# Another order of work on the five engines of an image-and-text transformer block

## The chip, the cores and the metric

The kernel runs on all 8 cores of one Trainium2 chip, two dies of four cores. Each core takes 8 of the 64 images and works by itself. The metric is the device time of the slowest core in microseconds, the median of the runs.

## What is computed

Every image is cut into 196 patches of 768 numbers, projected to 192, and joined with a class token and 77 text tokens: 274 tokens. Then one attention block, whose weights come from three rounds of Sinkhorn scaling in place of a softmax, with 12 heads of 16, and one feed-forward block of width 768. The reference, cut to what matters:

```python
h = concat([cls, patches @ W + b, txt])                     # 274 x 192
x = layernorm(h)
q, k, v = heads(x @ Wq + bq), heads(x @ Wk + bk), heads(x @ Wv + bv)
s = q @ k.T / 4                                             # 12 heads, 274 x 274
for _ in range(3):
    u = u + log_mu - logsumexp(s + u[:, None] + v_[None, :], axis=-1)
    v_ = v_ + log_mu - logsumexp(s + u[:, None] + v_[None, :], axis=-2)
ctx = exp(s + u[:, None] + v_[None, :]) * n @ v
h = h + (ln_g * normalise(ctx @ Wo + bo + x) + ln_b)
h = h + gelu(layernorm(h) @ W0.T + b0) @ W1.T + b1
```

## The kernel before

A software pipeline over the 8 images of a core. There is no scheduler at run time: each engine's instruction stream is written out by a function one_pass(it), called for every pass it, and a job whose image lies outside 0 to 7 is left out. In one pass an engine does jobs of several images: some of image it (the end of the block), some of it + 1, it + 2 and it + 3. The engines wait for one another by semaphores only, and each works its own stream in order, so the order in one_pass decides what stands behind a wait.

The jobs on the matmul engine (PE), named as in the table PE_PASS:

- Score tiles. An image has 27 (9 for each group of 4 heads), each 128 x 274, and they are computed three times: S0 (function score_tile with FIRST, for the row sums), S1 (COLUMNS) and S2 (PLAN). Each tile goes to one of four PSUM banks, score0 to score3, used in a ring. For S0 and S1 the vector engine (DVE) takes each row's maximum (max_tile, line 1072), and the scalar engine (ACT) then the exp with its sum (exp_tile, line 931), which frees the bank. For S2 ACT does the exp alone (PL).
- L and M turn the logarithms of the sums (turn_logs), which SyncE (SP) then copies to the extra rows of q_stack and k_stack (store_logs) that the next tiles read.
- H4, H5, H6 and C (half_sum and context, line 643) are sums over PL and G with 32 columns, T4, T5, T6 (turn, lines 656 and 658) turn their results.
- W_0 to W_2: output projection (out_proj, line 717). X_0, X_1: turn_h2, line 725. G_0 to G_5: ffn_up, line 743, then gelu on ACT. O_0 to O_2: ffn_down, line 754, 128, 128 and 18 rows, then ffn_out on DVE.
- E_0, E_1: patch projection (embed, line 769). N_0, N_1: turn_hn, line 725. QK_0 to QK_2: project, line 789. V_0 to V_2: values, line 809, and 815 for V_2.

All jobs but the tiles share four other PSUM banks, work0 to work3. Class Schedule counts through PE_PASS to say which bank each job has:

```python
for it in self.passes:
    for kind, indices, ahead in PE_PASS:
        ...
            places[name, it + ahead] = (len(places) % n, len(places) // n)
```

DVE has, beside the maxima, the layer norms of the attention output and of h2 (output_statistics, residual, residual_add, residual_statistics, normalise), the sums and splits behind W, E, N, X, QK, V and O, and the weights between half sums. GpSimd (POOL) takes inverse roots (rstd), adds residuals (residuals, line 573) and the output bias into h2b_sb (add_output_bias, line 558), for which ffn_out waits. SP issues the loads and stores. The prediction speaks of four stages of a pass: the columns stage (from the end of C_2, the last half sum, to G_0), the feed-forward stage (to the first S2 tile), the plan stage (to the last S2 tile) and the half-sum stage.

Of the kernel before, what the change touches and what calls it, by code (L numbers as in the profile page):

```python
# [17 lines left out]
E = 192  # L31
H = 12
D = E // H
S = 274
# [40 lines left out]
def column_of(k):  # L75
# [5 lines left out]

PE_PASS = (
    ("T6", range(1, 2), 0), ("H6", range(2, 3), 0), ("C", range(1, 2), 0), ("T6", range(2, 3), 0),
    ("L", None, 1), ("S0", range(0, 4), 2), ("V", range(1, 2), 2), ("C", range(2, 3), 0),
    ("S0", range(4, 6), 2), ("V", range(2, 3), 2), ("W", range(0, 1), 0), ("S1", range(0, 3), 1),
    ("W", range(1, 2), 0), ("S1", range(3, 4), 1), ("W", range(2, 3), 0), ("S1", range(4, 7), 1),
    ("E", range(0, 1), 3), ("S1", range(7, 11), 1), ("E", range(1, 2), 3),
    ("S1", range(11, 24), 1), ("X", range(0, 2), 0), ("S1", range(24, 27), 1),
    ("S0", range(6, 7), 2), ("G", range(0, 4), 0), ("S0", range(7, 11), 2), ("M", None, 1),  # L90
    ("G", range(4, 6), 0), ("N", range(0, 2), 3), ("O", range(0, 1), 0), ("S2", range(0, 4), 1),
    ("O", range(1, 2), 0), ("S2", range(4, 8), 1), ("O", range(2, 3), 0), ("S2", range(8, 12), 1),
    ("QK", range(0, 1), 3), ("S2", range(12, 14), 1), ("QK", range(1, 2), 3),
    ("S2", range(14, 17), 1), ("H4", range(0, 1), 1), ("S2", range(17, 21), 1),
    ("QK", range(2, 3), 3), ("S2", range(21, 23), 1), ("T4", range(0, 1), 1),
    ("S2", range(23, 24), 1), ("V", range(0, 1), 3), ("S2", range(24, 26), 1),
    ("H4", range(1, 2), 1), ("S2", range(26, 27), 1), ("H5", range(0, 1), 1),
    ("S0", range(11, 15), 2), ("T4", range(1, 2), 1), ("H4", range(2, 3), 1),
    ("H5", range(1, 2), 1), ("S0", range(15, 16), 2), ("T4", range(2, 3), 1),
    ("S0", range(16, 19), 2), ("T5", range(0, 1), 1), ("H5", range(2, 3), 1),  # L100
    ("S0", range(19, 23), 2), ("T5", range(1, 2), 1), ("H6", range(0, 1), 1),
    ("S0", range(23, 26), 2), ("T5", range(2, 3), 1), ("S0", range(26, 27), 2),
    ("T6", range(0, 1), 1), ("H6", range(1, 2), 1), ("C", range(0, 1), 1),
)

AHEAD, BEHIND = 4, 0

class Schedule:

    def __init__(self, B):
# [1415 lines left out]
```

## Time and profile before

| | us |
|---|---|
| median of 3 runs (665.22 to 667.6) | 667.04 |
| the profiled execution, slowest core | 666.5 |
| its fastest core | 657.0 |
| PE, DVE, ACT, POOL busy | 567.3, 405.1, 397.4, 105.0 |

The profile is of one execution, of core 5. Times are from the start of the span. PE stands for matmuls, PEld for weight loads, PEclk for the granted clock of the matmul engine as a share of full speed. A chain row names the work or the wait that the end of the execution was waiting for at that time.

### The profile page before, as it was taken

To read this page: it belongs to the slowest core of one execution; us is meant where nothing else is said; L and a number is where in the kernel's file an instruction comes from. 1 tells how busy PE (TensorE), PEld (TensorE's weight loads), DVE (VectorE), ACT (ScalarE), POOL (GpSimd) and SP (SyncE) were. 2 spreads that over 40 slices of the span, in tenths; PEclk is the share of its full clock that TensorE was granted. 3 is DMA by queue.
4 is the path that set the end of the run, shared out by engine and by line. 5 is a ranking of instruction groups with operands and counts; after the bars stand their busy time and mean duration, and the time that the engine had idled before them with its cause. 6 is when DMAs were issued, how large, how long until landed. Compare 5 with 4: busy or idle time off the path is not lost.

```text
span 666.5 us, 14761 instructions; the slowest of 8 cores (657.0 to 666.5 us)
## 1 busy us (share of the span) xinstructions
PE 567.3 (85%) x5312; PEld 370.2 (56%) x5312; DVE 405.1 (61%) x1456; ACT 397.4 (60%) x1523; POOL 105.0 (16%) x156
## 2 busy tenths in 40 slices
PE   3456587897999799988999799979997899789947
PEld 3445243454765577566756576548653665355426
DVE  4626766869566955688367927694658515661250
ACT  1012666667776667756785858576766677377202
POOL 2305806901200120001100210012001000010020
PEclk9657575998899959995799769985998589969988
DMA  5431210111012100300011101100020000000000
GB/s 131 124 84 58 64 37 6 43 42 38 5 46 53 37 4 16 81 25 16 19 49 36 37 6 50 48 0 2 23 74 2 2 14 2 3 1 15 2 0 14
DMA packets 29257, 21.83 MB, mean 33 GB/s; under 512 B 4969, under 2 KB 27650, under 8 KB 29186
## 3 DMA queue, kind: packets, MB, share of 16 engines
q1 hardware_dynamic: 29186, 20.90, 11.4%
q8 instruction: 43, 0.70, 0.4%
q14 instruction: 28, 0.23, 0.1%
HBM read 8.25 MB, written 1.68 MB: 15 GB/s over the span
## 4 chain that ended last, share of the span: by engine, by line
PE 64%; DVE 12%; issue 10%; ACT 6%; SPq 4%; DMA 2%; POOL 1%; POOLq 0%; DVEq 0%; ACTq 0%
PE work L643 18%; PE score L633 10%; PE work L743 9%; PE work L754 8%; PE work L769 5%; DVE neg_c L1072 4%; PE work L717 3%; ACT G L931 3%; PE work L789 3%; PE work L656 2%; PE work L658 2%; ACT score L931 1%; PE work L809 1%; PE score L629 1%; DVE h_sb L1254 1%
## 5 line engine op out<-in xcount | busy, mean ns | idle before, releaser
L931 ACT ACTIVATE score<-score,neg_r 128x274 f32<-128x274 f32 x216 | 99.6, 463 | 64.7 <-DVE neg_r L1072 63.9
L931 ACT ACTIVATE G<-score,neg_c 128x274 f32<-128x274 f32 x216 | 103.5, 491 | 44.5 <-DVE neg_c L1072 44.4
L1072 DVE TENSOR_REDUCE neg_r<-score 128x1 f32<-128x274 f32 x216 | 82.7, 434 | 47.3 <-PE score L633 46.1
L633 PE MATMUL score<-k_stack,q_stack 96*128 96x274 bf16 (+1 forms) x384 | 85.0, 311 | 19.2 <-DMA k_stack<-qk_parts 10.8
L931 ACT ACTIVATE PL<-score 128x274 f32<-128x274 f32 x216 | 83.1, 411 | 20.7 <-PE score L633 14.3
L1072 DVE TENSOR_REDUCE neg_c<-score 128x1 f32<-128x274 f32 x216 | 83.1, 430 | 6.8 <-PE score L633 5.5
L633 PE MATMUL score<-q_stack,k_stack 99*128 99x274 bf16 x192 | 52.1, 326 | 29.9 <-ACT G L931 28.2
L643 PE MATMUL work<-PL,w_a 128*32 128x274 f32 x1152 | 76.9, 400 | 0.0
L633 PEld LDWEIGHTS score<-k_stack,q_stack 96*128 96x128 bf16 (+1 forms) x384 | 33.0, 103 | 61.7 <-issue 22.3
L547 POOL TENSOR_TENSOR rstd_b<-mv_b,minus_half 128x3 f32<-128x3 f32 x8 | 7.0, 871 | 371.2 <-DVE mv_b L1214 371.2
L754 PE MATMUL work<-w_sb,gT 128*128 128x192 f32 (+1 forms) x288 | 61.5, 372 | 1.8 <-ACT gT L985 1.2
L1285 DVE TENSOR_TENSOR out_sb<-work,h2b_sb 128x192 f32<-128x192 f32 (+1 forms) x24 | 8.5, 354 | 83.5 <-PE work L754 83.5
L754 PEld LDWEIGHTS work<-w_sb,gT 128*128 128x128 f32 (+1 forms) x288 | 48.6, 190 | 9.9 <-ACT gT L985 2.5
L769 PE MATMUL work<-tok_w_sb,x_sb 128*128 128x192 f32 (+1 forms) x192 | 40.7, 372 | 11.0 <-DMA h_sb<-in_cls 11.0
L633 PEld LDWEIGHTS score<-q_stack,k_stack 99*128 99x128 bf16 x192 | 17.5, 100 | 56.4 <-ACT G L931 50.5
L931 ACT ACTIVATION_READ_ACCUMULATOR PL<-score 128x1 f32 x216 | 47.5, 220 | 0.0
L643 PEld LDWEIGHTS work<-PL,w_a 128*32 128x32 f32 x1152 | 33.0, 111 | 23.6 <-issue 4.0
L931 ACT ACTIVATION_READ_ACCUMULATOR score<-score,neg_r 128x1 f32 x216 | 44.4, 206 | 0.0
L931 ACT ACTIVATION_READ_ACCUMULATOR G<-score,neg_c 128x1 f32 x216 | 44.3, 205 | 0.0
L985 ACT ACTIVATE gT<-work,b_sb 128x274 f32<-128x274 f32 x48 | 22.8, 490 | 34.1 <-PE work L743 34.0
L769 PEld LDWEIGHTS work<-tok_w_sb,x_sb 128*128 128x128 f32 (+1 forms) x192 | 35.1, 197 | 14.1 <-issue 11.5
L958 ACT ACTIVATE sums<-work 128x274 f32<-128x274 f32 x48 | 19.4, 404 | 38.7 <-PE work L643 38.7
(158 smaller groups left out, 1024.5 us busy)
## 6 DMA issues: line engine op xcount, KB each, us to landing
x_sb<-in_x SPq DMA_DIRECT2D x8, 588.0 KB, 3.9
q_stack<-qk_parts SPq DMA_DIRECT2D x48, 72.0 KB, 2.6
k_stack<-qk_parts SPq DMA_DIRECT2D x48, 72.0 KB, 2.6
k_stack<-qk_parts SPq DMA_DIRECT2D x48, 36.0 KB, 2.0
q_stack<-qk_parts SPq DMA_DIRECT2D x48, 36.0 KB, 2.0
out_tokens<-out_sb SPq DMA_DIRECT2D x8, 192.0 KB
tok_w_sb<-in_tok_w SPq DMA_DIRECT2D x1, 576.0 KB
gT<-in_w_fc SPq DMA_DIRECT2D x1, 576.0 KB, 12.4
```

Source lines behind the costliest of these rows:

```text
L633: last = nc.tensor.matmul(score[ring][:, 0:S], still[:, h, P * c:P * c + P], move[:, h, 0:S], start=True, stop=True)
L643: last = nc.tensor.matmul(bank[32 * j:32 * j + 32, 0:S], weights(i), matrix[:, k, :], start=(c == 0), stop=(c == 2))
L656: nc.tensor.transpose(bank[:, P * c:P * c + P], rows[:, g, P * c:P * c + P], ident[:])
L717: last = nc.tensor.matmul(bank[0:ROWS[t], 0:E], ctxT[:, g, P * t:P * t + ROWS[t]], wo_sb[:, g, :], start=(g == 0), stop=(g == GROUPS - 1))
L743: last = nc.tensor.matmul(bank[:, 0:S], w0_part[w][:, half, P * c:P * c + P], h2T_part[t][:, half, :], start=(i == 0), stop=(i == len(PROD ...
L754: last = nc.tensor.matmul(bank[0:ROWS[t], 0:E], gT[:, c, P * t:P * t + ROWS[t]], w1_sb[:, c, :], start=(c == 0), stop=(c == HC - 1))
L769: last = nc.tensor.matmul(bank[0:rows, 0:E], x_sb[:, c, P * t:P * t + rows], tok_w_sb[:, c, :], start=(c == 0), stop=(c == KC - 1))
L789: last = nc.tensor.matmul(bank[:, 0:S], wqk_part[w][:, half, b, :], hnT_part[t][:, half, :], start=(i == 0), stop=(i == len(PRODUCTS) - 1))
L931: nc.scalar.activation(dst, score[ring][:, 0:S], ACT.Exp, accum_out=total[:, col:col + 1], **bias).then_inc(score_free[ring], 1)
L958: nc.scalar.activation(dst, bank[0:dst.shape[0], 0:S], ACT.Copy)\
L985: nc.scalar.activation(gT[:, c, :], bank[:, 0:S], ACT.Gelu_apprx_tanh, bias=b0_sb[:, c:c + 1]).then_inc(freed(job, n), 1)
L1072: nc.vector.tensor_reduce((neg_r, neg_c)[phase][:, col:col + 1], tile[:, 0:S], op=ALU.max, axis=AX_X, negate=True).then_inc(max_ready[phas ...
```

## The change

The jobs, their instructions and operands stay as they are. The tables and the one_pass functions of all five engines are written in another order. The core of the diff (the ranges of the tiles and the rest of each function are left out):

```diff
 PE_PASS = (
-    ("T6", range(1, 2), 0), ("H6", range(2, 3), 0), ("C", range(1, 2), 0), ("T6", range(2, 3), 0),
...
+    ("S0", range(24, 26), 2), ("T6", range(0, 1), 1), ("T5", range(2, 3), 1),
...
-AHEAD, BEHIND = 4, 0
+AHEAD, BEHIND = 53, 0
...
-                rstd("b", mv_b, rstd_b, it)
-                add_output_bias(it)
-                rstd("c", mv_c, rstd_c, it)
-                rstd("f", mv_f, rstd_f, it + 3)
-                residuals(it + 3)
+                residuals(it + 52)
+                add_output_bias(it + 49)
+                rstd("b", mv_b, rstd_b, it + 50)
+                rstd("c", mv_c, rstd_c, it + 50)
+                rstd("f", mv_f, rstd_f, it + 53)
...
-                store_logs("L", 0, it + 1, q_stack, L_ROW)
-                load_x(it + 4)
-                store_logs("M", 1, it + 1, k_stack, M_ROW)
-                load_txt(it + 4)
-                store_out(it)
-                stack_parts(it + 3, 0)
-                stack_parts(it + 3, 1)
+                stack_parts(it + 35, 1)
+                load_x(it + 37)
+                store_logs("M", 1, it + 34, k_stack, M_ROW)
+                store_out(it + 32)
+                load_txt(it + 37)
+                stack_parts(it + 36, 0)
+                store_logs("L", 0, it + 35, q_stack, L_ROW)
```

The large offsets only shift which call of one_pass makes which job: each engine's stream is a sequence by itself, so what counts is the order within it. The start of a pass was moved too (it now begins two tiles before the end of S0), and image numbers are one higher for the same job. What moved between tiles on PE: E_0 from behind S1 tile 6 to behind 14, E_1 from behind 10 to behind 18; O_2 from the S2 tiles into the S1 tiles of the next image, behind tile 20; V_0 from the S2 tiles to behind S0 tile 3; V_1 from behind S0 tile 3 into the S1 tiles, behind 24; V_2 from behind S0 tile 5 to behind tile 8, between G_5 and O_0; N_0 and N_1 from before O_0 to behind it. DVE and ACT follow: their steps of these jobs are moved to like places.

PE between the first patch projection and the turning of h2, before (line 769 is E_0 and E_1, score<-q_stack,k_stack are S1 tiles, line 725 is X_0):

```order
L769 MATMUL work<-tok_w_sb,x_sb 128x192 x6
L633 MATMUL score<-q_stack,k_stack 128x274
L629 MATMUL score<-q_stack,k_stack 32x274 x4
L633 MATMUL score<-q_stack,k_stack 128x274 x2
L769 MATMUL work<-tok_w_sb,x_sb 68x192 x6
L633 MATMUL score<-q_stack,k_stack 128x274 x6
L629 MATMUL score<-q_stack,k_stack 32x274 x4
L633 MATMUL score<-q_stack,k_stack 128x274 x6
L725 MATMUL work<-ident,y_sb 96x128 x2
```

and the same stretch in the change, whose line numbers are 13 lower on PE (756 is embed, 620 and 616 the tiles, 741 is ffn_down, 712 the turn):

```order
L756 MATMUL work<-tok_w_sb,x_sb 128x192 x6
L620 MATMUL score<-q_stack,k_stack 128x274 x2
L616 MATMUL score<-q_stack,k_stack 32x274 x4
L620 MATMUL score<-q_stack,k_stack 128x274
L756 MATMUL work<-tok_w_sb,x_sb 68x192 x6
L620 MATMUL score<-q_stack,k_stack 128x274 x2
L741 MATMUL work<-w_sb,gT 18x192 x6
L620 MATMUL score<-q_stack,k_stack 128x274
L620 MATMUL score<-k_stack,q_stack 128x274
L620 MATMUL score<-q_stack,k_stack 128x274
L712 MATMUL work<-ident,y_sb 96x128 x2
```

Thirteen tiles between E_1 and X_0 have become six (one of them S0's), with O_2 among them.

PE from O_0 on, before (754 is O_0, O_1 and O_2, score<-k_stack,q_stack are S2 tiles, 789 is QK_0):

```order
L754 MATMUL work<-w_sb,gT 128x192 x6
L633 MATMUL score<-k_stack,q_stack 128x274 x4
L754 MATMUL work<-w_sb,gT 128x192 x6
L633 MATMUL score<-k_stack,q_stack 128x274 x4
L754 MATMUL work<-w_sb,gT 18x192 x6
L629 MATMUL score<-k_stack,q_stack 32x274 x4
L633 MATMUL score<-k_stack,q_stack 128x274 x3
L789 MATMUL work<-hnT_high,wqk_high 128x274 x2
```

and in the change, from V_2 (802) over O_0 and the turns of hn (712):

```order
L802 MATMUL work<-wv_sb,hnT_rest 32x192 x8
L620 MATMUL score<-k_stack,q_stack 128x274
L741 MATMUL work<-w_sb,gT 128x192 x6
L620 MATMUL score<-k_stack,q_stack 128x274
L712 MATMUL work<-ident,hn_sb 96x128 x2
L712 MATMUL work<-ident,hn_sb 96x18
L712 MATMUL work<-ident,hn_sb 96x128 x2
L712 MATMUL work<-ident,hn_sb 96x18
L620 MATMUL score<-k_stack,q_stack 128x274 x3
L741 MATMUL work<-w_sb,gT 128x192 x6
L620 MATMUL score<-k_stack,q_stack 128x274 x4
L776 MATMUL work<-hnT_high,wqk_high 128x274 x2
```

The hn turns have gone behind O_0, V_2 has come before it, and only one ffn_down stands among the first S2 tiles.

## Rows read from the trace of the kernel before

**Rows 1.** The page's head: span and the range of the cores.

```profile
span 666.5 us, 14761 instructions; the slowest of 8 cores (657.0 to 666.5 us)
```

**Rows 2.** The chain of waits, core 5: start, length, what (W_0 of four images).

```profile
149.10 1.17 PE work L717 x6
...
217.05 1.17 PE work L717 x6
...
503.71 1.17 PE work L717 x6
...
573.46 1.24 PE work L717 x6
```

**Rows 3.** Busy time by stretch, core 5: one pass, then its four stages.

```profile
core 5: us, PE busy (x) PEld busy (x) DVE busy (x) ACT busy (x) POOL busy (x), PEclk, DMA share, GB/s
292.84:364.50 71.66, 67.76 (x665) 45.53 (x665) 47.98 (x182) 49.25 (x190) 7.17 (x9) 0.86 0.12 33
...
287.54:307.51 19.97, 16.07 (x107) 10.08 (x105) 18.23 (x63) 14.79 (x60) 3.25 (x4) 0.88 0.10 31
307.51:323.33 15.82, 15.82 (x65) 13.44 (x65) 6.27 (x33) 9.75 (x28) 3.93 (x5) 0.50 0.02 6
323.33:337.34 14.01, 14.01 (x147) 10.16 (x148) 9.49 (x31) 10.76 (x54) 0.00 (x0) 1.00 0.05 17
337.34:359.20 21.86, 21.86 (x356) 11.85 (x349) 13.99 (x56) 13.95 (x52) 0.00 (x0) 1.00 0.25 65
```

**Rows 4.** The same view in slices of 2.24 us around the low clock.

```profile
299.56:301.80 2.24, 1.17 (x7) 0.39 (x7) 2.20 (x10) 2.24 (x10) 1.12 (x2) 1.00 0.43 172
301.80:304.04 2.24, 1.07 (x4) 0.30 (x3) 2.21 (x11) 1.61 (x8) 0.86 (x1) 0.74 0.00 0
...
321.96:324.20 2.24, 2.24 (x13) 1.96 (x12) 0.73 (x3) 1.01 (x6) 0.00 (x0) 0.69 0.01 4
```

**Rows 5.** Timeline of DVE and ACT in the next columns stage: start, length, what.

```profile
370.67 1.87 DVE L1072 TENSOR_REDUCE neg_c<-score 128x1 f32<-128x274 f32 x5
372.45 0.86 DVE L1208 BATCH_NORM_STATS2 stats_b<-h_sb 128x6 f32<-128x192 f32 x3
...
371.12 0.49 ACT L931 ACTIVATE G<-score,neg_c 128x274 f32<-128x274 f32 x1 [0.74 <-DVE neg_c L1072]
```

**Rows 6.** The chain of one pass: G, O_0, O_1, O_2, V_1, V_2.

```profile
307.51 5.54 PE work L743 x24
...
319.20 4.14 PE work L754 x12
...
323.87 1.95 PE work L754 x12
...
326.29 1.70 PE work L754 x10
...
357.05 0.64 PE work L809 x6
...
359.56 0.79 PE work L815 x16
```

**Rows 7.** The chain in the pass of image 0: two G jobs at full clock.

```profile
174.50 1.75 PE work L743 x12
```

**Rows 8.** Busy time by stretch on core 4: two passes, W_0 to W_0.

```profile
211.90:280.01 68.11, 63.85 (x665) 42.04 (x665) 47.95 (x182) 49.01 (x191) 7.17 (x9) 0.92 0.13 35
280.01:351.63 71.62, 67.73 (x666) 45.50 (x665) 47.92 (x182) 49.11 (x191) 7.18 (x9) 0.86 0.12 33
```

**Rows 9.** Timeline: an exp of the plan stage, v_sb on DVE, POOL's sums.

```profile
328.91 0.39 ACT L931 ACTIVATE PL<-score 128x274 f32<-128x274 f32 x1
...
360.42 0.35 DVE L1371 TENSOR_TENSOR v_sb<-work,bv_sb 128x192 f32<-128x192 f32 x1
...
316.21 1.56 POOL L573 TENSOR_TENSOR hn_bo<-hn_sb,bo_sb 128x384 f32<-128x384 f32 x2 [5.78 <-DVE hn_sb L1270]
...
299.15 1.53 POOL L558 TENSOR_TENSOR h2b_sb<-h_sb,b_sb 128x384 f32<-128x384 f32 x2 [3.07 <-DVE h_sb L1254]
```

More of the change, by code:

```diff
@@ new lines, in one_pass @@
+                ffn_down(it, 2)
+                score_tile(it + 2, COLUMNS, 21)
+                score_tile(it + 3, FIRST, 5)
+                score_tile(it + 2, COLUMNS, 22)
+                turn_h2(it + 1, 0)
+                score_tile(it + 2, COLUMNS, 23)
+                turn_h2(it + 1, 1)
+                score_tile(it + 2, COLUMNS, 24)
+                values(it + 3, 1)
+                for k in range(25, TILES):
+                    score_tile(it + 2, COLUMNS, k)
+                ffn_up(it + 1, 0)
@@ L913, in _ @@
+                h6(it + 2, 0)
+                h5(it + 2, 2)
+                for k in range(22, 24):
+                    score_tile(it + 3, FIRST, k)
+                t5(it + 2, 1)
             for it in schedule.passes:
@@ new lines, in one_pass @@
+                output_statistics(it + 1)
+                for k in range(11, 15):
+                    max_tile(it + 2, COLUMNS, k)
+                residual(it + 1)
+                for k in range(15, 17):
+                    max_tile(it + 2, COLUMNS, k)
+                embed(it + 4, 0)
+                residual_add(it + 1)
+                max_tile(it + 2, COLUMNS, 17)
+                residual_statistics(it + 1)
+                max_tile(it + 2, COLUMNS, 18)
+                embed(it + 4, 1)
@@ new lines, in one_pass @@
+                for k in range(19, 21):
+                    max_tile(it + 2, COLUMNS, k)
+                normalise(it + 1, h2_sb, y_sb, mv_c, rstd_c, "c", h2n_ready)
+                max_tile(it + 2, COLUMNS, 21)
+                max_tile(it + 3, FIRST, 5)
+                max_tile(it + 2, COLUMNS, 22)
+                ffn_out(it, 2)
+                for k in range(23, 25):
+                    max_tile(it + 2, COLUMNS, k)
+                h2_low(it + 1, 0)
+                h2_low(it + 1, 1)
@@ new lines, in one_pass @@
+                ffn_out(it + 1, 0)
+                hn_low(it + 4, 0)
+                kappa_weights(it + 2)
+                hn_low(it + 4, 1)
+                first_half_weights(it + 2, 0)
+                take_qk(it + 4, 0)
+                split_qk(it + 4, 0)
+                ffn_out(it + 1, 1)
+                first_half_weights(it + 2, 1)
+                take_qk(it + 4, 1)
+                t4(it + 2, 0)
+                split_qk(it + 4, 1)
+                for k in range(11, 13):
+                    max_tile(it + 3, FIRST, k)
```

422 lines of the change are left out of this document (199 added, 223 removed).

## The prediction

> **What bounds the kernel now.** First the spans of the cores [rows 1]: 657.0 to 666.5 us; I read the slowest, core 5. Its 666.5 us and the median of 667.04 us of the three runs are the same within 0.1%, so I sum against 666.5 and take the result as the time.
>
> Then the chain of waits, which gives the passes [rows 2]: the first output projection (W_0, line 717) of images 0, 1, 5 and 6 starts at 149.10, 217.05, 503.71 and 573.46. So the span is 149.1 of head, a pass of 67.95, four passes of (503.71 - 217.05)/4 = 71.67, one of 69.75, and 93.0 for image 7 and the tail. The four like passes are where a new order counts most.
>
> One such pass in stages [rows 3]: columns 19.97, feed-forward 15.82, plan 14.01, half sums 21.86, together 71.66. PE is busy without a break in the last three. In the columns stage it is not: busy 16.07 of 19.97, while DVE is busy 18.23. What is late there is DVE, which lays the 27 maxima (five in 1.87) between the layer-norm steps (three stats 0.86, and more), and ACT waits 0.74 for a maximum before its next exp [rows 5]. Score tiles go through a ring of four banks, so PE stands until that exp frees one.
>
> What follows is dearer than the stall. The granted clock [rows 4] is 1.00 at 299.56, 0.74 in the slice to 304.04, 0.50 after, and only in the slice from 321.96 does it climb (0.69). So about 20 us after the thin stretch run at the lower level, 1.2 GHz, the whole feed-forward stage with them (0.50 in [rows 3]). There 24 matmuls of line 743 take 5.54 [rows 6], 0.231 each; at the upper level 12 take 1.75 [rows 7], 0.146 each. What that costs in sum is shown by core 4 [rows 8]: two passes of the same work, 68.11 at a mean clock of 0.92 and 71.62 at 0.86. The share at half clock is 16% of 68.11 = 10.9 in one, 28% of 71.62 = 20.1 in the other: 3.5 us for 9.2 us of low clock, 0.38 per us.
>
> **The change, stage by stage.** No instruction is added or removed.
>
> Columns stage. PE gets O_2 and V_1 into it and loses V_2, which stood in front of the first projections; the tile S0_5 changes places inside it. DVE bounds the stage, so its own sum decides: ffn_out 2 comes (0.35) and the v_sb addition of V_2 goes (0.35), both about the size of that job in [rows 9]; one maximum goes (0.37). So 19.97 - 0.4 = 19.6. O_2 and V_1 cost nothing there, because PE has 19.97 - 16.07 = 3.9 idle and takes in 2.05 + 0.64 - 0.79 = 1.9. Without that cover they would cost these 1.9.
>
> Feed-forward stage. V_2 comes in: 0.79 at full clock [rows 6], at most twice that at half. At half clock throughout the stage is 15.82 + 1.6 = 17.4. N_0 and N_1 now stand behind O_0.
>
> Plan stage. O_2 leaves: ten matmuls in 1.70 [rows 6] and two more at the same 0.17, so 2.05; V_0 leaves: six in 0.65, like V_1's 0.64. 14.01 - 2.7 = 11.3 for PE. Now ACT is as late: 27 exps and two copies of the same size, 0.39 each [rows 9], are 11.3 as well, with DVE's weights between. I take 11.6.
>
> Half-sum stage. V_1 (0.64) leaves, V_0 (0.65) takes its place: 21.9.
>
> GpSimd. add_output_bias moves behind residuals, so h2b waits for both pairs of residual sums after hn is normalised, 1.56 each, then takes its own 1.53 [rows 9]: 4.6 us. ffn_out 0 waits for it on DVE, and behind it in DVE's queue stand hn_low 0, kappa_weights, hn_low 1 and the first weights, and for hn_low waits PE's QK_0. From the normalising to QK_0 PE has O_0 (1.95 or more), both N turns, three tiles and O_1 (1.95), over 5 us, so I set 0.2 inside the 11.6. If O_0 and O_1 ran earlier than that, up to 1 us a pass would show. On SyncE the output store now stands behind the M rows and in front of the text load; nothing on the chain waits for either.
>
> **The clock** is the term that the trace of before bounds and does not settle. Bounds by rows: the low stretch lasts as before (no gain), or vanishes (20.1 x 0.38 = 7.6 per pass). For a shorter one: E_0 moves from behind tile 6 to behind tile 14, E_1 from behind 10 to behind 18, and O_2 stands behind 20, so the run of bare tiles between E_1 and turn_h2, 13 tiles in which the clock fell, is cut in pieces; and O_0 follows G_5 with no hn turn between. Against it: the seven tiles from W_2 to E_0 now stand bare, and between O_2 and turn_h2 three more while DVE does the second layer norm, so the clock may fall just later; and the longest run of G is three jobs, not four. I take 7 us less low stretch, nearest to the short case of core 4: 7 x 0.38 = 2.7, of the feed-forward stage. 17.4 - 2.7 = 14.7.
>
> A pass: 19.6 + 14.7 + 11.6 + 21.9 = 67.8, 3.9 below 71.67. For four passes 15.4. The pass of 67.95 had the short low stretch already, and gets the moves alone at part clock: 1.5. The pass of 69.75 and the last one have fewer jobs to lay in: 2 each. Head and tail as before. 666.5 - 15.4 - 1.5 - 4 = 645.6, say 646.
>
> The Trainium skill (Perfetto Trace Analysis, section Identifying the Most-Contended Engine) says that matmul busy time is a poor measure of how near TensorE is to its limit. Read as a floor, the busy 67.76 of 71.66 would leave 3.9 a pass at most. Core 4 agrees with the page: the same 665 matmuls are 63.85 busy in one pass and 67.73 in the next.
>
> **Rivals.**
> 1. *The clock stays up.* Condition: no thin stretch is long enough any more. In the feed-forward stage turns and tiles are 15.82 - 36 x 0.231 - 4.14 = 3.4 at half clock, so 1.7; with G 36 x 0.146 = 5.3, O_0 1.95 and V_2 0.79 that is 9.7 for PE, as much as ACT's busy 9.75 there [rows 3], which follows it: 10.5. A pass is 63.6, 8.1 less. Total: 4 x 8.1 + 4.4 for the pass of 67.95 + 6.2 for that of 69.75 + 4 for the last = 47 less, 620. For: E_0, E_1 and O_2 lie 4 tiles apart at most. Against: the two bare places named above.
> 2. *The low stretch lasts as long as now.* Only the moves are left: 19.6 + 17.4 + 11.6 + 21.9 = 70.5, 1.2 a pass, 4.8 + 1.5 + 4 = 10 less: 656. For: every pass of core 5 but the first shows it.
> 3. *Slower.* The clock falls before G and rises only in the plan stage, since the three G, the M turn, the V_2 fragments and the hn turns each break the dense run. Then O_1 runs at half clock (4.14 for twelve in place of 1.95 [rows 6]) and QK_0 too (six matmuls like V_1's 0.64, so some 0.8 more): 70.5 + 3.0 = 73.5 a pass. 4 x 1.8 + 5.5 for the pass of 67.95 - 2 for the last = 11 more: 677. It decides from a low stretch 3 us longer than now, where 1.2 of gain is used up at 0.38 per us.
> 4. *It does nothing that shows.* The waits move and the ACT chain of the plan stage takes what PE is spared (11.3 against 11.3, any wait adds): 663 to 670.
> 5. Dense work on all cores brings a clock limit that holds in every stage: 677 or more. For it nothing: the granted clock is 1.00 for the 35.9 us of the two last stages [rows 3], in which PE never rests. The Trainium skill (TensorE: Matmul & The Clock Gate, Part 1) states such a limit, 13/16 of the clock, once three cores of a die run dense matmuls; no stretch here shows it.
>
> **How the numbers follow.** Forecast 0.44 (its own range 636 to 654); clock up 0.14; low as long 0.21; slower 0.13; nothing 0.06; limit 0.02. Predicted 646. The range goes from 613 (clock up, less the 7 that my stage sums may be off) to 668, which leaves out most of the slower case and of the limit, and a sliver below. Faster by over 0.5%, which is about what a measurement of this kernel can tell from no change (under 663.7): 0.44 + 0.14 + 0.20 = 0.78. Within 0.5%: 0.08. Slower: 0.14.
>
> **What would show it.** In the profile after: passes of some 68 us between the first W rows; DVE busy over 90% of the columns stage, of 19 to 20 us; O_2 (the 18-row line 741 matmuls) inside it with no wait of DVE behind; plan stage under 12.5 with ACT's waits for PE nearly gone; low stretches of 10 to 14 us. The prediction is wrong in its clock term if these last 20 or none, and in its structure if the columns stage is over 21 or PE waits for hnT_low or for PL in the plan stage.

## The result, and the profile after

Forecast were 646 and a gain of 21. The measured time lies in the range 613 to 668, on the side forecast, but the gain is a third of the forecast one.

The page of after has a new slowest core, core 3, and PE's busy row has a hole that no page of a steady kernel should have:

```profile
span 656.8 us, 14752 instructions; the slowest of 8 cores (645.1 to 656.8 us)
...
PE   3366679982099999999999999999999899889957
...
PEclk9676577995559996999689999997899789979988
```

Each digit is 16.4 us. The 2 and the 0 are the tenth and eleventh slice, 148 to 181 us; PE stands still in them from 153.4 to 180.3. To find what the rest does, I take the starts of the first W job of each image, in the chain of waits of core 3 (line 704 of after is 717 of before), and the start of image 0's from the timeline of PE:

```profile
135.30 1.21 PE L704 MATMUL work<-wo_sb,ctxT 128*128 128x192 f32 x6
```

```profile
232.39 1.16 PE work L704 x6
...
301.28 1.13 PE work L704 x6
...
370.00 1.21 PE work L704 x6
...
433.53 1.21 PE work L704 x6
...
502.49 1.13 PE work L704 x6
...
565.76 1.24 PE work L704 x6
```

Beside [rows 2] that is the whole balance of the two profiled executions (span before 666.5, after 656.8):

| stretch | before, core 5 | after, core 3 | change | forecast |
|---|---|---|---|---|
| head, to W_0 of image 0 | 149.1 | 135.3 | -13.8 | 0 |
| pass of image 0 | 67.95 | 97.1 | +29.1 | -1.5 |
| five passes, images 1 to 5 (before 573.46 - 217.05) | 356.4 | 333.4 | -23.0 | -17.4 |
| image 6's pass, image 7, tail | 93.0 | 91.0 | -2.0 | -2 |
| sum | 666.5 | 656.8 | -9.7 | -21 |

So the steady passes gained more than forecast, and one pass lost 29 that the forecast did not know of. Two passes of after, first W to first W, and then the stages of each. The first runs 301.28 to 370.00, the second 370.00 to 433.53. Here a stage begins at the first W, so these four rows run to G_0, to the first S2 tile, to the last S2 tile, to the next W; PEclk is the mean granted clock (1.00 is 2.4 GHz, 0.50 is 1.2):

```profile
core 3: us, PE busy (x) PEld busy (x) DVE busy (x) ACT busy (x) POOL busy (x), PEclk, DMA share, GB/s
301.28:370.00 68.72, 66.62 (x665) 44.65 (x665) 48.07 (x182) 49.11 (x190) 7.12 (x9) 0.90 0.12 34
370.00:433.53 63.53, 61.03 (x665) 39.83 (x665) 47.93 (x182) 48.61 (x190) 7.15 (x9) 1.00 0.13 38
...
301.28:318.92 17.64, 15.78 (x101) 10.48 (x100) 17.11 (x60) 13.23 (x53) 1.71 (x2) 0.98 0.15 44
318.92:334.32 15.40, 15.40 (x82) 12.98 (x83) 6.97 (x32) 9.58 (x25) 5.42 (x7) 0.58 0.07 20
334.32:347.31 12.99, 12.83 (x134) 8.51 (x138) 7.44 (x30) 11.64 (x59) 0.00 (x0) 1.00 0.01 2
347.31:370.00 22.69, 22.60 (x358) 12.68 (x351) 16.56 (x63) 14.67 (x56) 0.00 (x0) 1.00 0.20 54
...
387.61:397.55 9.94, 9.69 (x82) 8.18 (x83) 6.77 (x31) 9.07 (x27) 4.75 (x6) 1.00 0.08 23
```

and a pass of before cut in the same way (core 5, first W at 288.60), of which [rows 3] had the stages from the end of C_2 on:

```profile
288.60:307.20 18.60, 14.70 (x89) 9.30 (x85) 17.01 (x60) 13.79 (x55) 3.25 (x4) 0.88 0.11 33
307.20:323.10 15.90, 15.90 (x65) 13.60 (x66) 6.58 (x34) 10.06 (x29) 3.93 (x5) 0.50 0.02 6
323.10:337.30 14.20, 14.20 (x147) 10.31 (x149) 9.45 (x31) 10.72 (x54) 0.00 (x0) 0.99 0.05 17
```

Columns 18.60 to 17.64, plan 14.20 to 12.99, half sums 23.00 to 22.69; the feed-forward stage is 15.90 before, and 15.40 or 9.94 after: it is the low clock or its absence that makes passes of 68.7 or of 63.5. A mean clock of 0.90 over 68.72 us means 20%, 13.7 us, at the lower level, where before had 28% of 71.66, 20.1 us. Of the four full passes on core 3 (images 1 to 4) three have such a stretch, at 68.7 to 69.0 us and a mean clock of 0.90, and one, 63.53, has none. The pass of image 5, which has fewer jobs, stands at 63.27 with 0.92, 10 us low, where before had 69.75 with 0.80, 28 us low.

**The hole.** What PE waits for, over the whole of core 3 (total, times, longest), names one wait that before does not have:

```profile
PE work L730 <- POOL b_sb L525: 26.8, 1, 26.8
PE score L620 <- ACT G L932: 14.2, 44, 1.4
```

Line 730 is the G jobs. The first one of image 0 waits until GpSimd has made the feed-forward weights ready: scale_up(0), scale_up(1) and scale_down multiply the weights in SBUF by factors and split them into a high and a low part, once for the launch. Both kernels do this in GpSimd's one_pass in two halves, the first with the residuals of image 1, the second with those of image 2; the diff moves residuals to the top of one_pass and leaves the two ifs at its end. So the halves, which stood right behind residuals, now stand behind the three inverse roots, and GpSimd takes its queue in order. The timeline of GpSimd in after:

```profile
141.88 0.88 POOL L534 TENSOR_TENSOR rstd_b<-mv_b,minus_half 128x3 f32<-128x3 f32 x1 [24.64 <-DVE mv_b L1219]
147.99 0.85 POOL L534 TENSOR_TENSOR rstd_c<-mv_c,minus_half 128x3 f32<-128x3 f32 x1 [5.23 <-DVE mv_c L1219]
155.40 0.85 POOL L534 TENSOR_TENSOR rstd_f<-mv_f,minus_half 128x3 f32<-128x3 f32 x1 [6.56 <-DVE mv_f L1219]
156.20 0.41 POOL L502 MEMSET out_sb<- 96x384 f32 x1
...
179.84 0.40 POOL L525 TENSOR_SCALAR b_sb<-b_sb,coef_out 128x48 f32<-128x48 f32 x1
```

It stood idle for 24.64 us in front of rstd b of image 0, then for 5.2 and 6.6 more, and only then began 24.0 us of work (156.20 to 180.24) for which it had had time. In the kernel before (core 5) the same work ran from 109.70 to 134.24, ahead of these roots, and its first G started at 167.7 with no wait for it. Its timeline of GpSimd, first and last instruction of the second half and then the roots of image 0 and image 3:

```profile
109.70 0.41 POOL L515 MEMSET out_sb<- 96x384 f32 x1
...
133.84 0.40 POOL L538 TENSOR_SCALAR b_sb<-b_sb,coef_out 128x48 f32<-128x48 f32 x1
155.71 0.88 POOL L547 TENSOR_TENSOR rstd_b<-mv_b,minus_half 128x3 f32<-128x3 f32 x1 [21.47 <-DVE mv_b L1214]
...
162.68 0.86 POOL L547 TENSOR_TENSOR rstd_c<-mv_c,minus_half 128x3 f32<-128x3 f32 x1 [1.58 <-DVE mv_c L1214]
169.99 0.85 POOL L547 TENSOR_TENSOR rstd_f<-mv_f,minus_half 128x3 f32<-128x3 f32 x1 [6.45 <-DVE mv_f L1214]
```

The first half went the same way, from 59.6 to 81.6 before to 92.3 to 114.0 after.

The pass of image 0 lost more than the wait. Outside the hole PE ran some 17 us of it at the lower clock (mean 0.93 over its first 18.1 us, 0.86 over its last 52.1), where before had 10.9 (0.92 over 67.95). At 0.38 per us that is some 2.4 more.

### The profile page after: what moved, and what is told of

It reads as the page before. It is cut to its first block, busy times and chain, and to the rows that moved or that the text cites. A ratio compares the mean times of both kernels' runs of the same rounds, so it can differ in the third digit from the quotient of the medians.

```text
span 656.8 us, 14752 instructions; the slowest of 8 cores (645.1 to 656.8 us)
## 1 busy us (share of the span) xinstructions
PE 553.4 (84%) x5312; PEld 361.6 (55%) x5312; DVE 398.3 (61%) x1456; ACT 395.1 (60%) x1523; POOL 103.5 (16%) x156
## 4 chain that ended last, share of the span: by engine, by line
PE 53%; DVE 9%; ACT 8%; issue 2%; POOL 0%; DVEq 0%; ACTq 0%; POOLq 0%
PE work L630 19%; PE work L730 8%; PE score L620 7%; PE work L741 7%; ACT PL L932 4%; DVE neg_c L1077 4%; PE work L704 3%; PE work L643 3%; ACT G L932 2%; PE work L645 2%; DVE stats_b L1213 1%; PE score L616 1%; PE work L802 1%; PE work L776 1%; DVE y_sb L1246 1%
## 5 line engine op out<-in xcount | busy, mean ns | idle before, releaser
L1077 DVE TENSOR_REDUCE neg_r<-score 128x1 f32<-128x274 f32 x216 | 87.1, 435 | 79.2 <-PE score L620 65.6
L620 PE MATMUL score<-k_stack,q_stack 96*128 96x274 bf16 (+1 forms) x384 | 88.0, 304 | 19.2 <-DMA k_stack<-qk_parts 8.7
L620 PE MATMUL score<-q_stack,k_stack 99*128 99x274 bf16 x192 | 50.4, 304 | 15.7 <-ACT G L932 12.8
L620 PEld LDWEIGHTS score<-k_stack,q_stack 96*128 96x128 bf16 (+1 forms) x384 | 30.9, 100 | 57.6 <-issue 15.3
L741 PE MATMUL work<-w_sb,gT 128*128 128x192 f32 (+1 forms) x288 | 58.9, 362 | 1.2 <-issue 0.6
L730 PE MATMUL work<-h2T_high,w_high 96*128 96x274 f32 x96 | 30.2, 409 | 28.1 <-POOL b_sb L525 26.8
L986 ACT ACTIVATE gT<-work,b_sb 128x274 f32<-128x274 f32 x48 | 22.5, 489 | 52.2 <-PE work L730 52.1
L741 PEld LDWEIGHTS work<-w_sb,gT 128*128 128x128 f32 (+1 forms) x288 | 46.0, 180 | 10.6 <-issue 4.7
L932 ACT ACTIVATION_READ_ACCUMULATOR PL<-score 128x1 f32 x216 | 50.1, 232 | 0.0
L756 PE MATMUL work<-tok_w_sb,x_sb 128*128 128x192 f32 (+1 forms) x192 | 39.1, 362 | 9.8 <-DMA h_sb<-in_cls 9.8
L620 PEld LDWEIGHTS score<-q_stack,k_stack 99*128 99x128 bf16 x192 | 18.1, 98 | 43.5 <-ACT G L932 32.5
L730 PEld LDWEIGHTS work<-h2T_high,w_high 96*128 96x128 f32 x96 | 22.1, 277 | 30.9 <-POOL b_sb L525 27.1
```

The costliest lines, as they stand in the source:

```text
L620: last = nc.tensor.matmul(score[ring][:, 0:S], still[:, h, P * c:P * c + P], move[:, h, 0:S], start=True, stop=True)
L730: last = nc.tensor.matmul(bank[:, 0:S], w0_part[w][:, half, P * c:P * c + P], h2T_part[t][:, half, :], start=(i == 0), stop=(i == len(PROD ...
L741: last = nc.tensor.matmul(bank[0:ROWS[t], 0:E], gT[:, c, P * t:P * t + ROWS[t]], w1_sb[:, c, :], start=(c == 0), stop=(c == HC - 1))
L756: last = nc.tensor.matmul(bank[0:rows, 0:E], x_sb[:, c, P * t:P * t + rows], tok_w_sb[:, c, :], start=(c == 0), stop=(c == KC - 1))
L932: nc.scalar.activation(dst, score[ring][:, 0:S], ACT.Exp, accum_out=total[:, col:col + 1], **bias).then_inc(score_free[ring], 1)
L986: nc.scalar.activation(gT[:, c, :], bank[:, 0:S], ACT.Gelu_apprx_tanh, bias=b0_sb[:, c:c + 1]).then_inc(freed(job, n), 1)
```

## The experiments

Theory: the late second half is a one-off stall of 26.8 us, and the rest of the new order brings what the stages say, with the clock as its largest term. Rivals: the stall covers something else that is late too; the head of after is early just because the preparation is late; the passes owe their gain to the order and not to the clock.

### Both halves of the preparation first

```diff
                 residuals(it + 52)
+                if it + 52 == 1: mix_factors(); scale_up(0)
+                if it + 52 == 2: scale_up(1); scale_down()
                 add_output_bias(it + 49)
                 rstd("b", mv_b, rstd_b, it + 50)
...
                 rstd("f", mv_f, rstd_f, it + 53)
-                if it + 52 == 1: mix_factors(); scale_up(0)
-                if it + 52 == 2: scale_up(1); scale_down()
```

> The changed kernel with one edit: both halves of the feed-forward weight preparation on GpSimd stand directly behind residuals of their image, as in the kernel before, and no longer behind the inverse roots (rstd b, c, f). Theory, late preparation: in the changed kernel the first G job waited 26.8 us for b_sb, in the one pass from image 0 to image 1 (97.1 us, against 67.95 before). With the second preparation run early, that pass is some 69 us and nothing else changes: 658.8 - 26.8 = 632, between 626 and 637. Rival, a stall that hides behind another: something else is late in that pass too (the score ring, the low clock), and the time falls by under 10, to 649 or more. Rival, the head pays: the changed kernel starts W_0 of image 0 at 135.3 and not at 149.1 because GpSimd's preparation no longer stands ahead of rstd f of image 2; then W_0 goes back to some 145 to 149 and the time is 640 to 646.

Measured 637.3 (four runs), ratio to before 0.9554 (0.9503 to 0.9604), against 0.9894 of the changed kernel. On core 3 the pass of image 0 fell from 97.1 to 70.8, so the stall is gone in full. But the first W starts at 142.5 in place of 135.3; over the eight cores the middle one is 142.4 here, 136.4 in after, 144.0 in before. So the gain of the head has three parts. Of the 13.8 in the table above, 6.2 are the choice of the cores (core 5 of before starts late, core 3 of after early). Of the 7.6 that the middle core gains, some 6 belong to the late preparation, and the new order by itself gives 1.6, from one profile each. Theory and the third rival both hold: the time lies between the numbers of the two.

### Only the second half first

```diff
                 residuals(it + 52)
+                if it + 52 == 2: scale_up(1); scale_down()
...
                 if it + 52 == 1: mix_factors(); scale_up(0)
-                if it + 52 == 2: scale_up(1); scale_down()
```

> The changed kernel with only the second half of the weight preparation moved ahead of the inverse roots; the first half stays behind rstd f of image 2. Theory, late preparation: the second half then runs right behind residuals of image 2, which ended at 117.2, takes 24.0 and ends at 141.3, just before rstd b of image 0 is wanted (141.9). So the stall goes as in the kernel with both moved: 632, at most 636. Rival, the first half matters by itself: 5 us or more above the kernel with both moved, since rstd b or the first W and X jobs come later. Rival, the head pays for early preparation: this kernel is then faster than the one with both moved, by up to 10.

623.9 in two runs, ratio 0.9354 (0.9284 to 0.9424). The second half ends just before rstd b of image 0 is wanted, as worked out: that one waited 1.17 us and ran at 143.72. The first W starts at 136.4 on the middle core, as in after, and the pass of image 0 is 69.8 on core 3. The third mechanism of the expectation, early preparation costs the head, holds, but it is not all: the head gives 6 of the 13 us against the kernel with both halves first (637.3). The rest is in the passes, where fewer have a low stretch. Why they are fewer the runs do not show. The same kernel in more runs:

> The changed kernel with only the second half of the weight preparation ahead of the inverse roots, once more and in more rounds, for an interval: two runs gave 624. Beside it stands the kernel with the repeated products, 620 in five. Theory: 621 to 627; in the single cores one to three of five steady passes have a low stretch and are 65.6 to 69.3 long, the others 63.1 to 63.6. Rival: the two runs were lucky and the median is 630 or more, near the 639 of the kernel with both preparations first, so that the place of the first half did not matter.

Ratio 0.9388 (0.9333 to 0.9443), five runs from 621.8 to 629.7. In its profile single cores have one or two long passes (65.5 to 69.3) of the four full ones, and the first W starts between 136.0 and 142.5. Both differ from core to core, and the slowest of eight sets the time.

### What an early preparation costs the head

In the kernel with both halves first the second half runs beside the half sums of image 0. Its timeline on core 3, first GpSimd, then VectorE, then ScalarE:

```profile
116.84 3.44 POOL L518 TENSOR_TENSOR w_low<-gT,w_high 96x1536 fp32r<-96x1536 f32 x1
```

```profile
116.69 0.22 DVE L1171 RECIPROCAL recip<-work 128x12 f32<-128x12 f32 x1
116.95 3.35 DVE L1175 TENSOR_TENSOR w_b<-recip,inv_kappa 128x12 f32<-128x12 f32 x1
```

```profile
120.69 0.47 ACT L932 ACTIVATE score<-score,neg_r 128x274 f32<-128x274 f32 x1 [4.82 <-DVE neg_r L1077]
```

A product of 12 columns, 0.17 to 0.21 elsewhere, took 3.35 and ended at 120.30, with GpSimd's subtraction (120.28). The maxima behind it came late, ScalarE stood 4.82, PE 1.9. Every other core has the same sight with one small VectorE instruction: w_b 3.35 on core 5, w_a with 4 columns 3.25 on core 7 and 1.71 on the others, each ending within 0.05 of GpSimd's subtraction. The kernel before has it too (core 5: w_b 1.95, both ending at 129.6). I cut GpSimd's two large instructions into two halves by three slices of 256 columns:

```diff
-                scaled(pool.tensor_copy(high[:], w0_raw))
-                scaled(nc.gpsimd.tensor_tensor(low[:], w0_raw, high[:].bitcast(F32), ALU.subtract))
+                for h, s in cuts:
+                    scaled(pool.tensor_copy(high[:, h, s], w0_raw[:, h, s]))
+                for h, s in cuts:
+                    scaled(nc.gpsimd.tensor_tensor(low[:, h, s], w0_raw[:, h, s],
+                                                   high[:, h, s].bitcast(F32), ALU.subtract))
```

> The kernel with both preparations first, with GpSimd's two large instructions of the second half (the cast to w_high, 1.46 us, and the subtraction to w_low, 3.44) cut into six pieces of 256 columns each; same values. In the kernel with both preparations first a VectorE instruction that reads and writes SBUF alone, w_b of 128x12, took 3.35 us in place of 0.2: it began at 116.95 and ended at 120.30, and GpSimd's subtraction ran from 116.84 to 120.28; ScalarE then waited 4.8 and TensorE 1.9. Theory, the two engines exclude each other from SBUF for a whole instruction: with pieces of 0.6 us the longest VectorE instruction of this kind there is under 1.2, and the first W job starts 2 to 4 earlier than 142.5 (the middle core of both kernels). Rival, w_b was slow for another reason, as a late operand: an instruction of 2 us or more is still there, and W starts where it did. The whole time moves by the same 2 to 4 at most, which the low stretches of the single passes (5.4 each) may cover.

GpSimd now takes longer (the six subtractions 5.05 in place of 3.44) and disturbs less. Timeline of core 3, the longest instruction of VectorE in the stretch last:

```profile
118.45 5.05 POOL L521 TENSOR_TENSOR w_low<-gT,w_high 96x256 fp32r<-96x256 f32 x6
```

```profile
120.41 0.90 DVE L1373 TENSOR_TENSOR qk_parts<-qk_r,qk_parts 128x274 bf16<-128x274 f32 x1
```

The product w_b itself meets the cast here and takes 0.17 on core 3; on five other cores it meets a piece of the subtraction and takes 0.81. The longest is the 0.90 above, 0.45 where GpSimd is idle. The first W starts at 139.9 on the middle core, 2.5 earlier than 142.4 (4.3 on core 3, nothing on core 0): the theory of whole-instruction exclusion holds, and it explains some 40% of the 6 us that the head pays. Where the rest goes stays open. The profiled run took 627.3. The Trainium skill (SBUF — State Buffer, section Who interferes with whom) says that a VectorE instruction with two SBUF inputs and a GpSimd instruction that reads SBUF exclude each other, and that whichever comes second waits for the whole of the first. The trace agrees: started 0.11 after, ended 0.02 after.

### The late half in the kernel before

```diff
                 rstd("b", mv_b, rstd_b, it)
-                add_output_bias(it)
+                if it != 0: add_output_bias(it)
                 rstd("c", mv_c, rstd_c, it)
                 rstd("f", mv_f, rstd_f, it + 3)
+                if it == 0: scale_up(1); scale_down(); add_output_bias(0)
                 residuals(it + 3)
...
-                if it + 3 == 2: scale_up(1); scale_down()
```

> The kernel before with one edit: the second half of the weight preparation stands behind rstd b, c of image 0 and f of image 3, as in the changed kernel, and ahead of the bias of image 0; every other order is that of before. Theory, late preparation: rstd f of image 3 ran at 170.0, so the 24 us of work end at 195 in place of 134, and the first G job, which started at 167.7, starts at some 195: 27 us more, 690 to 697. Rival: what stands on GpSimd at that place is covered by other work or given back in the next passes, and the time stays within 5 us of the kernel before.

688.8, ratio 1.0326 (1.0253 to 1.0399): 22 us slower by this edit alone. The stall is the same one, in the waits of PE and in the pass of image 0 (core 1):

```profile
PE work L745 <- POOL b_sb L538: 26.9, 1, 26.9
```

```profile
145.80:240.40 94.60, 63.72 (x669) 41.54 (x665) 48.12 (x182) 49.10 (x191) 29.20 (x32) 0.80 0.09 25
240.40:308.20 67.80, 63.64 (x669) 41.96 (x665) 47.97 (x182) 49.01 (x191) 7.20 (x9) 0.92 0.13 35
```

That pass is 94.6 in place of 67.9, 26.7 more. The time grew by 5 less than that, and I had not counted why. On core 1 the head is 1.8 shorter (W_0 of image 0 at 145.8, 147.6 in before), and the pass behind the stall, in the second row, is 67.8 at a mean clock of 0.92, where before has 71.6 at 0.86, 3.8 more. All other passes are equal.

### The clock: filling the thin stage

PE rests in the columns stage (17.64 less 15.78 above). I had each wide score tile of that stage, from number 5 on, multiplied twice into its own bank, the same values over themselves:

```diff
-                    last = nc.tensor.matmul(score[ring][:, 0:S], still[:, h, P * c:P * c + P],
-                                            move[:, h, 0:S], start=True, stop=True)
+                    for _ in range(2 if phase == COLUMNS and k >= 5 else 1):
+                        last = nc.tensor.matmul(score[ring][:, 0:S], still[:, h, P * c:P * c + P],
+                                                move[:, h, 0:S], start=True, stop=True)
```

> The kernel with both preparations first, and in the columns stage every wide score tile from number 5 on is multiplied twice into its own bank (the second product overwrites the first with the same values): 19 or so matmuls of 0.12 us more in a stage in which TensorE has some 3.9 us idle. It adds work and computes the same. Theory, the clock falls in the thin columns stretch because TensorE rests there: with less rest the granted clock stays at 1.00, every pass is some 63.5 us as the passes without a low stretch were in the changed kernel, in place of 66.7 in the mean, and the time is 16 to 20 below that of the kernel with both preparations first: 610 to 618. Rival, the low stretch comes whatever TensorE does in the columns stage: the clock rows are the same, the time is equal or up to 10 more (1 to 2 us of matmuls a pass).

Measured 623.1 (four runs), ratio 0.9342 (0.9276 to 0.9407), against 637.3 without the repeats: 14 less for 19 matmuls more in each pass. The passes of images 1 to 4 are 63.5 to 63.9 on every core, as the theory says. The time is above its 610 to 618, as the pass of image 0 keeps a low stretch (70.7 on most cores, mean clock 0.88 on core 1). With the other find added:

> Both things that helped together: only the second half of the weight preparation moved ahead of the inverse roots, and each wide score tile of the columns stage from number 5 on multiplied twice into its own bank (same values). Theory, the parts add: the first W job starts at some 137 (142.5 and 137.1 were read without and with the first half left late), and each of the five steady passes is 63.5 with no low stretch. 623.2 of the kernel with both preparations first and the repeats, less 5.4 of head: 618, between 615 and 621. Rival, the repeats only shift which passes have the low stretch: equal to the kernel without repeats, 624 or more.

619.9 in six runs (614.8 to 622.2), ratio 0.9311 (0.9269 to 0.9352): **faster than both kernels of this case**, 46 us under before by the ratio. Two of its passes on core 5 and the stages of one, cut as above:

```profile
137.90:201.40 63.50, 60.66 (x672) 40.13 (x672) 47.66 (x181) 48.68 (x190) 12.03 (x17) 1.00 0.12 33
...
328.50:392.40 63.90, 62.52 (x684) 41.14 (x684) 48.02 (x183) 48.67 (x190) 7.16 (x9) 1.00 0.13 37
```

```profile
328.50:346.60 18.10, 17.21 (x118) 11.76 (x119) 16.99 (x60) 13.37 (x53) 1.71 (x2) 1.00 0.14 42
346.60:356.40 9.80, 9.69 (x81) 8.20 (x82) 6.78 (x31) 8.92 (x25) 4.73 (x6) 1.00 0.09 25
356.40:369.39 12.99, 12.84 (x131) 8.58 (x134) 7.62 (x30) 11.64 (x59) 0.72 (x2) 1.00 0.02 6
```

The columns stage pays 0.5 (18.10 against 17.61 to 17.64), the feed-forward stage keeps 9.8. Even the pass of image 0, which had a low stretch in the kernels so far, has none. Against the kernel without repeats in its two sets of runs (0.9354 and 0.9388) the gain is 0.4 to 0.8%, and the intervals overlap, so it is not shown as a gain in time. The repeats are not free either: the pass of image 6 is 62.2 here and 57.9 to 59.8 there.

More of the same, three products in the stages of images 1, 6 and 7:

> As the kernel with the second preparation first and the repeats, but for the columns stages that have least other work (images 1, 6 and 7) the tiles are multiplied three times. Theory, rest of TensorE in the columns stage is what lets the clock fall: the low stretch of 10 to 17 us in the pass of image 0 and the 10 to 13 us in the last two passes shrink or go; at 0.39 per us that is 4 to 9 less: 609 to 614. Rival, these low stretches come from the missing feed-forward and embed work elsewhere in those passes, or the third product lengthens a stage that maxima bound: no change within 2, or some 3 more.

620.5, ratio 0.9325 (0.9270 to 0.9379): no gain, the rival. The pass of image 6 fell from 62.2 to between 59.7 and 61.0, but that of image 5 grew by up to 2, and the pass of image 0 was 64.2 on five cores and 68.5 to 71.4 on three. The start of the first W alone does not decide which: 141.1 went with 64.2, 139.5 with 68.5 on one core and 71.4 on another.

And the same repeats in the kernel before:

> The kernel before with one edit: each wide score tile of the columns stage from number 5 on is multiplied twice into its own bank (same values). Theory, the 20.5 us of low clock in each pass of the kernel before follow the rest of TensorE in the columns stage and cost 0.38 per us: without them a steady pass is 71.7 - 7.8 = 64, and the time is 666.5 - 5 x 7.8 = 628, between 624 and 640. Rival, the new order of work itself, and not the clock, is what makes the passes of the changed kernel shorter: the passes stay over 70 and the time within 5 of 666.5.

665.9, ratio 1.0010 (0.9945 to 1.0075): the time is the rival's, but the passes are neither theory's (core 1: the pass of image 0, one of the steady passes, the feed-forward stage of that one, the pass of image 6):

```profile
152.00:225.30 73.30, 70.94 (x687) 47.26 (x683) 48.20 (x182) 49.24 (x191) 7.19 (x9) 0.84 0.12 32
294.20:362.90 68.70, 65.92 (x688) 43.04 (x684) 48.20 (x182) 49.16 (x191) 7.17 (x9) 0.93 0.12 35
...
314.11:325.30 11.19, 11.07 (x66) 9.65 (x65) 6.43 (x34) 8.52 (x23) 3.88 (x5) 0.81 0.01 2
...
566.20:634.60 68.40, 61.26 (x569) 36.77 (x569) 27.20 (x109) 35.35 (x131) 3.24 (x4) 0.80 0.02 5
```

The steady pass went from 71.65 to 68.7 as its low clock went from 20.1 to 9.6 us (14% of 68.70). At 0.38 per us these 10.5 are 4.0, and the columns stage, 19.9 in place of 18.6, takes 1.3 back: 2.7 against 2.95 measured, so the price fits. But the pass of image 0 went from 67.9 to 73.3 (mean clock 0.92 to 0.84), that of image 6 from 62.6 to 68.4 (0.89 to 0.80), and the first W starts 4.4 later on this core. In the order of before the repeats remove some of the low stretch, move some of it to other passes, and cost the rest of the gain themselves. My number took for granted that the stretch would go.

### Where O_2 stands

O_2 put back into the plan stage, in the kernel with the second half first and the repeats:

```diff
-    ("S1", range(19, 21), 2), ("O", range(2, 3), 0), ("S1", range(21, 22), 2),
+    ("S1", range(19, 22), 2),
...
-    ("O", range(1, 2), 1), ("S2", range(3, 7), 2),
+    ("O", range(1, 2), 1), ("S2", range(3, 7), 2), ("O", range(2, 3), 1),
```

> The kernel with the second preparation first and the repeats, and the third feed-forward output job (O_2, twelve matmuls, 2.05 us, with its addition on VectorE) put back into the plan stage of its own image, as in the kernel before. Theory of the prediction, O_2 costs nothing in the columns stage, where VectorE is what is late, and its full 2.05 in the plan stage, where TensorE never rests: seven passes of 2 us more, 630 to 634. Rival, ScalarE is as late as TensorE in the plan stage (11.3 against 11.3): O_2 is hidden there, and the time stays within 3 of the kernel it starts from. Rival, the clock: the columns stage gets thinner by O_2 and the low stretches come back in spite of the repeats: 5.5 a pass more, 640 or above.

672.3 (three runs), ratio 1.0110 (1.0042 to 1.0178), against 0.9311 of the kernel that it starts from: some 53 us for one job of 2.05. The plan stage was 18.2 in place of 13.0. I had placed VectorE's addition of O_2 behind that of O_1, which stands behind the first weights and the splits of QK_0, and PE waited 1.8 for the bank. So once more, with both additions ahead of these:

```diff
+                ffn_out(it + 1, 1)
+                ffn_out(it + 1, 2)
                 first_half_weights(it + 2, 0)
                 take_qk(it + 4, 0)
                 split_qk(it + 4, 0)
-                ffn_out(it + 1, 1)
-                ffn_out(it + 1, 2)
```

> As the kernel with O_2 back in the plan stage (675 us; its plan stage was 18.2 in place of 13.0, in a pass where TensorE waited 1.8 for VectorE's addition of O_2 and ScalarE 3.7 for a copy), but VectorE adds O_1 and O_2 before the first weights and QK_0's splits, where the kernel before has them, and not behind. Theory, the bank: O_2 in the plan stage costs TensorE its own 2.05, and the other 3 came from an addition that stood too late in VectorE's queue and kept a work bank. Then the plan stage is 15 to 15.5, a pass without a low stretch 65.6, the time 632 to 640. Rival, O_2 there costs 5 by itself, as every job put among the plan tiles does that empties ScalarE's ring: the plan stage stays over 17 and the time over 660.

660.3, ratio 0.9869 (0.9783 to 0.9954). Core 3: a pass without a low stretch, its stages from the first W to G_0, and the plan stage, and then the pass that follows it:

```profile
344.50:410.20 65.70, 62.92 (x685) 41.17 (x684) 48.41 (x182) 48.91 (x190) 7.16 (x9) 1.00 0.13 36
344.50:362.60 18.10, 15.62 (x108) 10.68 (x107) 16.92 (x59) 13.38 (x53) 1.71 (x2) 1.00 0.15 43
...
372.42:387.42 15.00, 14.93 (x143) 9.60 (x146) 8.06 (x31) 11.80 (x59) 0.72 (x2) 1.00 0.02 6
...
410.20:483.10 72.90, 70.38 (x684) 47.40 (x684) 48.41 (x183) 49.64 (x190) 7.15 (x9) 0.88 0.08 22
```

By itself O_2 costs what the theory says: the columns stage is 18.10 with and without it, the plan stage 15.00 against 12.99, the pass 65.7. What the theory left out stands in the last row: with O_2 gone the columns stage rests more (18.10 less 15.62, where it was 18.10 less 17.21), and in spite of the repeats the clock falls again in three of the four full passes of this core, at up to 7.4 a pass. By the ratios this kernel is 37 us slower than the one that it starts from, and so are its seven passes (481.4 in sum against 443.8). Some 15 of them are the job itself (seven times 2.1); the other 22 fit the clock, as these passes have some 66 us more of the lower level, 25 us at 0.38. The time came out above both numbers of the expectation's theory, and at the rival's though not by its mechanism.

### The output bias on GpSimd

```diff
                 rstd("c", mv_c, rstd_c, it + 50)
+                add_output_bias(it + 50)
                 rstd("f", mv_f, rstd_f, it + 53)
```

(with its call at the top of the pass taken out; from the kernel with only the second half first)

> The kernel with only the second preparation first, and on GpSimd the output bias of the image placed ahead of rstd f and residuals of the later image, in place of behind both. Theory of the prediction: h2b came 4.6 us after the normalising and cost 0.2 us a pass at most. Here h2b is ready some 15 us before it is wanted, VectorE's wait for it (1.1 a pass) goes, and a pass without a low stretch stays within 0.3 of 63.5. Rival, VectorE's wait holds up the plan stage: passes of 62.5 or less.

VectorE's wait for h2b is gone from its list, and a pass without a low stretch is 63.2, as it was in the kernel it starts from (63.2). The term is 0. The profiled run took 632.6; six of its cores lie between 615.9 and 618.7, two at 631. On these two the first W starts at 143 in place of 135 to 138, and the pass of image 0 is 76.1 and 72.9 in place of 67.1, at a mean clock of 0.76 and 0.80 in place of 0.92. Why their heads are later stays open.

## Why the prediction was wrong, step by step

**The step that failed** is the term of the pass of image 0 ("gets the moves alone at part clock: 1.5"), and under it the paragraph on GpSimd, which priced only add_output_bias. That pass was to gain 1.5 and lost 29.1, of which 26.8 are one wait and some 2.4 more low clock. The paragraph followed GpSimd's work of the steady pass, and the new place of residuals in it; that two one-off pieces of 22 and 24 us stay at the end of the function, and so fall behind the roots, it put at nothing without a word. The trace of before had all that was needed: the second half from 109.70 to 134.24, rstd b and c of image 0 at 155.7 and 162.7, f of image 3 at 170.0, and the first G at 167.7. Putting 24 us behind the last of these gives a G at 195, 27 later. The kernel before with this one edit has the wait (26.9, as 26.8 in the changed kernel), and the changed kernel with the halves put first has it no longer.

**"Head and tail as before"** was wrong as well, the other way: the first W is 7.6 earlier on the middle core. Some 6 come from the later preparation, some 2.5 of that from VectorE being shut out while GpSimd works; 1.6 from the order.

**Columns stage**: 0.4 less forecast, 1.0 measured. That O_2 costs nothing there is right and was shown (18.10 with and without it, both with the repeats).

**Plan stage**: 2.4 less forecast, 1.2 measured (14.20 to 12.99), still bound by PE, busy 12.83 of it. That ScalarE would be as late is not what happened: it was busy 11.64. Two tiles of S0 now stand between the plan tiles and take a part of what O_2 and V_0 leave; I had not added them.

**Clock**: 7 us less low clock in every pass was forecast. A full pass with a low stretch has 6.4 less (20.1 to 13.7), but one of the four has none, and that of image 5 has 18 less, so over the five passes it is 57 us less, 11.4 a pass. That passes of the same work would differ I had not thought. The price was right: 68.72 less 63.53 is 5.2 for 13.7 us, 0.38 per us. By it the clock makes some 22 of the 23 us that the five passes gained, and the moves, forecast at 1.2 a pass, next to nothing beside it: an estimate from the mean clocks of these passes. The five passes were forecast at 339.0 in sum and measured at 333.4. The front of this document counts six tiles between E_1 and X_0; the rows show five.

**GpSimd's bias**: 0.2 forecast, 0 measured. **Half sums** and the end: as said.

So the rivals were drawn around the clock and the stages, and none of them stood where the new order lost most. On the two profiled cores the sum closes: 645.6, plus 30.6 for the pass of image 0, less 13.8 for the head, less 5.6 that the five passes gained beyond the forecast, is 656.8. That the time still fell, and fell inside the range, is luck: two gains that were not forecast made up for more than half of a loss that was not forecast. It lies near the 656 of rival 2 by the same luck, since the low stretch did not last as long as before.

## What to carry to other kernels

When an order is rewritten, list the work that occurs once as well as the steady pass, and look for each at what now stands ahead of it in its queue and how long that waits: here an in-order engine stood idle for 24.6 us in front of a root, with 24 us of needed work behind it, and that was nearly the whole loss. Place such work so that it ends before its first user and does not run beside work that it delays, in small pieces if VectorE has SBUF work beside it. And count a filler job twice where PE rests, once for its own time and once for the clock it holds up: moving O_2 out of the columns stage cost 15 us over a run in the one and some 22 in the other.

## What the runs showed of the hardware that I had not expected

- The clock's fall is not a property of the work alone: on one core, passes with the same instructions in the same order lasted 63.5 or 68.9, with a mean clock of 1.00 or 0.90. It went with PE's rest in the columns stage: 3.9 us of rest before, a low stretch in every pass; 1.9 after, in one to three of the four full passes by core; 0.9 with the repeats, in none of the four on any core. But 2.5 went with a stretch of 9.6 us in the steady passes of before with repeats, and with none in one pass of the kernel with O_2 back, so the rest of one stage does not settle it alone. Why the kernel with only the second half first had fewer of them than the one with both first stays open.
- Small VectorE instructions in SBUF ended with the GpSimd subtraction that they met, on all eight cores (up to 3.35 in place of 0.2), while VectorE's maxima, which read PSUM, ran beside the same subtraction at 0.4.
- More matmuls made the kernel faster: 19 more in each pass, 14 us less in all.
- With all eight cores at work, passes of 63.5 us in which PE was busy for 61 to 62 of them had a granted clock of 1.00: no lower limit for dense work appeared in them.
